# A pair's gates and v through memory in four transfers, the filter blocks at other places, seven filling matmuls for twelve

## What was changed

Three things change.

- Pairs 0 to 9 no longer go from `stage` to X3 in nine transfers (three images by three groups, shared by SP, POOL and at the end ACT). SP writes a pair to a DRAM tensor in one transfer, waits for it, and reads it back in three, one for each channel group. A staging slot is free once the write has landed. The last pair still goes directly in nine transfers: 2 on SP, 4 on ACT, 3 on POOL (before: 3 each). POOL issues transfers for the last pair only.
- The six filter blocks stand behind the last taps of (step, chunk) (1, 1), (2, 0), (2, 1), (3, 0), (3, 1), (4, 0); before they stood at (2, 0), (2, 2), (2, 4), (3, 0), (3, 2), (3, 4).
- The filling matmuls before the long convolution are 2 + 2 + 2 + 1 in place of 3 + 3 + 4 + 2.

```diff
+        tokens = nc.dram_tensor("token_rows", [SLOTS * POS, GROUPS * (ORDERS + 1) * DG], F32, kind="Internal").ap()
-        WARM_START, WARM_MOVE = 2, (3, 3, 4, 2)
+        WARM_START, WARM_MOVE = 2, (2, 2, 2, 1)
-        BLOCKS_AT = {(2 + n // 3, n % 3 * 2): [n] for n in range(ORDERS * GROUPS)}
+        BLOCKS_AT = {(1, 1): [0], (2, 0): [1], (2, 1): [2], (3, 0): [3], (3, 1): [4], (4, 0): [5]}
...
-                queue.wait_ge(moved[p % 4], 16 * sum(SP_PARTS[k] for k in range(p % 4, p + 1, 4)))
-                queue.wait_ge(moved_pool[p % 4], 16 * sum(POOL_PARTS[k] for k in range(p % 4, p + 1, 4)))
+                queue.wait_ge(written[p], 16)
...
-        POOL_PARTS = {p: 3 for p in range(len(PAIRS))}
-        ACT_PARTS = {len(PAIRS) - 2: 3, len(PAIRS) - 1: 3}
-        SP_PARTS = {p: len(PARTS) - POOL_PARTS.get(p, 0) - ACT_PARTS.get(p, 0) for p in range(len(PAIRS))}
+        LAST = len(PAIRS) - 1
+        SP_LAST, ACT_LAST, POOL_LAST = PARTS[:2], PARTS[2:6], PARTS[6:]
...
+        def write_rows(queue, p):
+            staged_both(queue, p)
+            dst = bass.AP(tokens.tensor, 2 * p * ROWS * ROW, [[ROW, ROWS], [ROWS * ROW, 2], [1, ROW]])
+            queue.dma_start(dst, staged(2 * p)[:, 0:2].rearrange("p t g a d -> p t (g a d)")).then_inc(written[p], 16)
+
+        def read_rows(queue, p):
+            queue.wait_ge(written[p], 16)
+            s0, n = 2 * p * TILE_IMAGES, 2 * TILE_IMAGES
+            if s0 + n > late_slots:
                 queue.wait_ge(toep_made, ORDERS * GROUPS)
+            for g in range(GROUPS):
+                src = bass.AP(tokens.tensor, s0 * POS * ROW + g * (ORDERS + 1) * DG,
+                              [[ROW, POS], [POS * ROW, n], [1, (ORDERS + 1) * DG]])
+                queue.dma_start(X3[g * POS:(g + 1) * POS, s0:s0 + n].rearrange("p b a d -> p b (a d)"),
+                                src).then_inc(moved, 16)
...
-            for p in range(len(PAIRS)):
-                move(sp, p, PARTS[:SP_PARTS[p]], moved[p % 4])
+            for p in range(LAST):
+                write_rows(sp, p)
+                read_rows(sp, p)
+            move_last(sp, SP_LAST, moved_last)
...
-                        if t % 2:
-                            move(pool, t // 2, PARTS[len(PARTS) - POOL_PARTS[t // 2]:], moved_pool[t // 2 % 4])
-            for p in range(DVE_SCALES // 2, len(PAIRS)):
-                move(pool, p, PARTS[len(PARTS) - POOL_PARTS[p]:], moved_pool[p % 4])
+            move_last(pool, POOL_LAST, moved_pool)
...
-            for p, n in ACT_PARTS.items():
-                move(act, p, PARTS[SP_PARTS[p]:SP_PARTS[p] + n], moved_act)
+            move_last(act, ACT_LAST, moved_act)
...
-            for k in (3, 0, 1, 2):
-                if k == (len(PAIRS) - 1) % 4:
-                    warm_up(WARM_MOVE[3])
-                pe.wait_ge(moved[k], 16 * sum(SP_PARTS[p] for p in range(k, len(PAIRS), 4)))
-            for k in range(4):
-                pe.wait_ge(moved_pool[k], 16 * sum(POOL_PARTS[p] for p in range(k, len(PAIRS), 4)))
-            pe.wait_ge(moved_act, 16 * sum(ACT_PARTS.values()))
+            pe.wait_ge(moved, 16 * GROUPS * LAST)
+            warm_up(WARM_MOVE[3])
+            pe.wait_ge(moved_last, 16 * len(SP_LAST))
+            pe.wait_ge(moved_pool, 16 * len(POOL_LAST))
+            pe.wait_ge(moved_act, 16 * len(ACT_LAST))
```

More of the change, by code:

```diff
@@ L200, in build @@
         vtok_ready = sem("vtok_ready")
-        moved = [sem(f"moved{k}") for k in range(4)]
-        moved_pool = [sem(f"moved_pool{k}") for k in range(4)]
+        written = [sem(f"written{p}") for p in range(TILES // 2)]
+        moved = sem("moved")
+        moved_last = sem("moved_last")
+        moved_pool = sem("moved_pool")
         moved_act = sem("moved_act")
@@ L305, in build, with staged_both @@
         PARTS = [(j, g) for j in range(TILE_IMAGES) for g in range(GROUPS)]
-        POOL_PARTS = {p: 3 for p in range(len(PAIRS))}
-        ACT_PARTS = {len(PAIRS) - 2: 3, len(PAIRS) - 1: 3}
-        SP_PARTS = {p: len(PARTS) - POOL_PARTS.get(p, 0) - ACT_PARTS.get(p, 0) for p in range(len(PAIRS))}
+        LAST = len(PAIRS) - 1
+        SP_LAST, ACT_LAST, POOL_LAST = PARTS[:2], PARTS[2:6], PARTS[6:]
         DVE_SCALES = STEPS[-2][0]
-        def move(queue, p, parts, signal):
+        def staged_both(queue, p):
             if 2 * p < DVE_SCALES:
@@ L318, in move, with move_last @@
             queue.wait_ge(vtok_ready, 2 * p + 2)
-            t0 = 2 * p
-            if TILE_IMAGES * (t0 + 2) > late_slots:
-                queue.wait_ge(toep_made, ORDERS * GROUPS)
+        ROW = GROUPS * (ORDERS + 1) * DG
+        def write_rows(queue, p):
[6 more added lines that the diff above has]
+            if s0 + n > late_slots:
+                queue.wait_ge(toep_made, ORDERS * GROUPS)
+            for g in range(GROUPS):
[3 more added lines that the diff above has]
+                                src).then_inc(moved, 16)
+        def move_last(queue, parts, signal):
+            staged_both(queue, LAST)
+            queue.wait_ge(toep_made, ORDERS * GROUPS)
+            t0 = 2 * LAST
             for j, g in parts:
```

## The computation

```python
h = concat(cls, patches @ proj_w.T + proj_b) + pos_embedding      # 64 x 37 x 192
u = layernorm(h)
z = conv3((u @ W_lin.T + b_lin).transpose(0, 2, 1)) + conv_b      # 576 channels
x0, x1, v = z[:, :192], z[:, 192:384], z[:, 384:] + u.T
f = h_param * (exp(alphas * t) + win_b); f = f / sum(abs(f), -2)
for i in range(2):
    v = v + softmax(x_i, axis=1) * (causal_conv(f[i], v) + Bmat[i] * v)
h = h + v + v @ W_out.T + b_out
h = h + fff(layernorm(h))                                         # a tree of depth 11
```

## Where the time went without the edit

| | before |
|---|---|
| median of 3 executions | 241.58 us (239.83 to 242.77) |
| the profiled execution's own time | 239.72 us |
| its span | 237.8 us |
| PE busy | 214.3 us (90%) |
| DVE busy | 154.6 us (65%) |
| ACT busy | 90.2 us (38%) |
| POOL busy | 72.6 us (31%) |
| mean granted TensorE clock | 0.964 of full |
| traffic of all queues | 23.40 MB, mean 98 GB/s |

### Its profile

How to read it: one execution, slowest core, us unless ns; L and a number is a source line. 1 busy time by engine, 2 the same in 40 slices (tenths; PEclk the granted TensorE clock), 3 DMA queues, 4 the chain that set the end, 5 groups by cost and what they waited for, 6 DMA issues and landing times.

```text
span 237.8 us, 3572 instructions
## 1 busy us (share of the span) xinstructions
PE 214.3 (90%) x1190; PEld 165.6 (70%) x1190; DVE 154.6 (65%) x426; ACT 90.2 (38%) x252; POOL 72.6 (31%) x105
## 2 busy tenths in 40 slices
PE   6899799999999999968867999999979999989564
PEld 3799578677677675424444449999958999877453
DVE  4258277667677668566798405666648877895933
ACT  2000323243559596774555100000027568724410
POOL 8220200202693573784675400000002222120900
PEclk9999999999999999997996799999999999999959
DMA  6999557663526112033133410000000000000415
GB/s 205 355 406 405 167 137 205 137 208 68 164 70 177 62 59 93 3 96 95 48 104 113 145 60 0 0 3 0 4 0 0 0 3 0 3 0 1 134 54 155
DMA packets 14602, 23.40 MB, mean 98 GB/s; under 512 B 3076, under 2 KB 10654, under 8 KB 14344
## 3 DMA queue, kind: packets, MB, share of 16 engines
q1 hardware_dynamic: 11196, 17.64, 23.9%
q10 hardware_dynamic: 1692, 3.32, 4.1%
q0 software_dynamic: 1696, 2.22, 3.4%
HBM read 14.93 MB, written 2.15 MB: 72 GB/s over the span
## 4 chain that ended last, share of the span: by engine, by line
PE 71%; DVE 10%; ACT 10%; issue 4%; DMA 3%; SPq 1%; DVEq 0%; ACTq 0%
PE bank L819 15%; PE bank L927 13%; PE bank L850 12%; PE bank L803 5%; PE bank L950 4%; ACT toep_sb L485 4%; DVE toep_sb L576 3%; PE bank L951 3%; PE bank L864 3%; DMA xbuf<-in_xT 3%; PE bank L942 3%; PE bank L831 2%; PE bank L987 2%; PE bank L962 2%; PE bank L961 2%
## 5 line engine op out<-in xcount | busy, mean ns | idle before, releaser
L611 DVE SCALAR_TENSOR_TENSOR zc<-bank,convw_sb,zc 128x432 f32<-128x432 f32 (+3 forms) x30 | 18.8, 628 | 28.4 <-ACT zc L471 28.3
L535 ACT COPY xbuf<-bank 64x120 f32<-64x120 f32 x66 | 16.5, 252 | 49.8 <-PE bank L942 48.6
L407 POOL TENSOR_SCALAR vareps<-mv 120x4 f32<-120x4 f32 (+1 forms) x12 | 2.9, 240 | 101.4 <-DVE mv L592 101.4
L927 PEld LDWEIGHTS bank<-X,toep_sb 120*120 120x120 f32 x256 | 31.3, 184 | 1.1 <-issue 0.5
L927 PE MATMUL bank<-X,toep_sb 120*120 120x128 f32 (+1 forms) x256 | 31.9, 289 | 0.0
L471 ACT ACTIVATE zc<-bank,convw_sb 128x444 f32<-128x444 f32 (+3 forms) x30 | 20.7, 699 | 29.1 <-PE bank L850 29.1
L850 PE MATMUL bank<-uTA,wlinA_sb 128*128 128x444 f32 (+3 forms) x60 | 27.3, 537 | 0.7 <-ACT uTB L454 0.7
L819 PE MATMUL bank<-wproj_sb,xbuf 128*120 128x192 f32 x144 | 26.7, 338 | 0.7 <-DMA xbuf<-in_xT 0.4
L426 POOL TENSOR_SCALAR stage<-stage,rsum 120x192 f32<-120x192 f32 x24 | 18.0, 759 | 29.1 <-DVE rsum L628 29.0
L819 PEld LDWEIGHTS bank<-wproj_sb,xbuf 128*120 128x120 f32 x144 | 24.0, 188 | 3.5 <-issue 1.9
L850 PE MATMUL bank<-uTB,wlinB_sb 128*128 128x444 f32 (+3 forms) x60 | 26.1, 517 | 0.0
(11 more groups left out here) (88 smaller groups left out, 363.9 us busy)
## 6 DMA issues: line engine op xcount, KB each, us to landing
toep_sb<-in_xT SPq DMA_DIRECT2D x10, 360.0 KB, 9.5
xbuf<-in_xT ACTq DMA_DIRECT2D x8, 360.0 KB, 5.0
X<-stage SPq DMA_DIRECT2D x45, 60.0 KB
toep_sb<-filter_rows SPq DMA_DIRECT2D x3, 793.8 KB
X<-filter_rows SPq DMA_DIRECT2D x3, 793.8 KB
out_rows<-h SPq DMA_DIRECT2D x11, 180.0 KB, 2.2
xbuf<-in_xT SPq DMA_DIRECT2D x4, 360.0 KB, 6.8
X<-stage POOLq DMA_DIRECT2D x24, 60.0 KB, 2.4
```

The costliest lines, as they stand in the source:

```text
L535: nc.scalar.copy(dst.rearrange("p (j l) -> p j l", j=TILE_IMAGES), src[:, g]).then_inc(vT_copied, 1)
L611: nc.vector.scalar_tensor_tensor(dst[:, :, 1:SEQ], src[:, :, 0:SEQ - 1], convw_sb[0:m, c, 1:2], dst[:, :, 1:SEQ], ALU.mult, ALU.add).then_ ...
L927: ins = mm(y_block(n)[:, :, j:j + wide], toep[i][:, d, :], X3[:, 0:IMAGES, ORDERS, d:d + wide], start=True, stop=True)
```

## Measured

The edit cost 1.3% of the run time.

The changed kernel takes 243.28 us (median of 20 executions, 242.44 to 245.19), the kernel before 240.69 us (20 executions, 238.41 to 242.77). The ratio is 1.013, 95% interval 1.0102 to 1.0158: slower by 1.3%, under the 2% that count as "slower" but clear of the measurement.

What follows compares the result with a forecast made beforehand. Twelve filling matmuls, not the moves, were taken to bound the stretch before the long convolution. Fewer fillings gave 3.5 us and moved filter blocks 2 us: 5.5 us off 241.58, so 236.1 us, range 232.0 to 240.5.

Steps and rivals of the forecast that it cites:

- My sum: Whole kernel: 3.5 us from fillings and moves plus 2 us from filter blocks, 5.5 us off 241.58, giving 236.1 us.
- the 3.3 to 4.3 that I expected: Between last turn and long convolution: gain in us from seven fillings, with all moves landed at 138 to 139 us.
- all has landed at 138 to 139 us: Ahead of the long convolution: estimated last landing of the moves, which should bound the stretch once TensorE finishes at 137.4 us.
- two landings of about 2.3 us in turn: Pair 9 through memory: a write and then reads, each landing in about 2.3 us, instead of one landing.
- SP issues far fewer transfers: Moves ahead of the convolution: fewer issues on SP, counted towards all having landed at 138 to 139 us.
- the rival: SP falls behind on pairs 8 and 9, landing 142 us, convolution starts at lower clock: 241.5 us; within 2% had 0.43.
- The filling, not the moving, bounds this stretch before: Last turn to convolution: twelve fillings take 11.95 us without a gap; the moves' traffic ends 3.3 us before the convolution.
- Of the blocks I expected 2 us: Step 3 and start of step 4: one filter block of two leaves the chain, less a little, about 2 us.

## Afterwards

### Why the prediction was wrong

I predicted 236.1 us (232.0 to 240.5), faster; the kernel took 243.28 us, against 240.69 us before.

**The main cause.** Sending a pair's gates and v through memory costs 8.8 us. With all pairs moved directly, and the filter blocks and the seven fillings left as the change has them, the kernel takes 234.49 us; with the change whole, 243.28 us. My sum had left 0.7 to 1.7 us for it (5 us for five fillings, less the 3.3 to 4.3 that I expected). On the chain of waits the last landing ahead of the long convolution goes from 137.11 us to 143.96 us.

**The step that failed** is the estimate that "all has landed at 138 to 139 us", made of "two landings of about 2.3 us in turn", so 4.6 us for pair 9. From the issue of its write to the landing of its reads pair 9 took 11.4 us, and its write went out 4.7 us after the pair was finished. The step is wrong in three ways.

- *Size.* The 2.3 us were read from transfers of 60 KB. A pair's write has 540 KB, and the last three took 4.43, 5.03 and 5.93 us; the reads of pair 9 landed 4.67 us after their last issue. Three earlier pairs, with little beside them, took 8.5 to 8.7 us from the issue of the write to the landing of the reads: that is the length of the two landings themselves. The Trainium skill, page "DMA: Bandwidth & Descriptors", section "Anatomy of one DMA — SWDGE (gpsimd) path", gives a transfer as about 2.0 us plus its bytes by 436 GB/s. By that page 552,960 bytes would take 3.3 us, an estimate for the write. The shortest write measured here took 3.6 us (issued by SP, where the page's fit is for GpSimd), so the page comes near the undisturbed case, and the measured 4.4 to 5.9 us decide.
- *Order.* SP writes a pair, waits for the landing, issues three reads, and only then comes to the next pair, 6.1 to 6.3 us a pair at the end (writes issued at 120.25, 126.31, 132.58 us). Pairs 8, 9 and 10 are finished at 123.9, 127.9 and 132.4 us, faster than that. So pair 9's write went out 4.7 us late. I had counted that SP issues far fewer transfers; what counts is the waits between them. With the next write issued ahead of the reads, and nothing else changed, pair 9 had landed 13.4 us after it was finished, not 16.1, and the time fell by 3.2 us, to 240.07 us.
- *Volume.* Even so the last landing of the reads, at 139.79 us, is 2.7 us behind the last one of direct transfers (137.11 us). Every byte moves twice while the pairs finish fastest: 246 against 118 GB/s from 119 to 131 us, and the reads of pair 9 then took 7.08 us from their last issue. With the 8.6 us of an undisturbed pair, pair 9 would have landed at about 136.5 us in the changed kernel (an estimate, 127.9 + 8.6), ahead of the last direct landing; order added 4.7 us to that and the other traffic 2.8 us. With pair 9 alone through memory (240.66 us) the same way took 9.9 us, so fewer pairs beside it shorten it.

**The follow-on cost: the clock.** After its fillings TensorE idled 8.1 us, from 135.9 to 144.0 us. The granted clock fell to 0.50 (1.2 GHz of 2.4), the one filling behind the wait took 2.08 us, and the convolution 32.98 us in place of 31.79. With nine more fillings it was 31.79 us again, though the time fell by only 0.6 us; in the profile of that run the fillings ended 1.5 us behind the last landing. Cleaner: with pairs 8 to 10 direct and TensorE idle twice, 1.39 and 1.12 us, the convolution took 34.52 us; with three more fillings and no idle stretch, 32.01 us, and the time fell from 238.23 to 237.07 us. The Trainium skill, page "TensorE: Matmul & The Clock Gate", section "Part 1: The HAM clock gate", says that the throttled state is the default and activity releases it; the trace agrees, with 0.50 after the idle stretch and 1.00 from 149 us on, when the convolution had kept TensorE busy. My sum had no term for it; I had put it only into the rival.

**What was right.** "The filling, not the moving, bounds this stretch before": yes. With direct moves and seven fillings, the time from the last turn to the convolution falls from 12.0 to 9.4 us (127.98 to 137.39), 2.6 us, where I had 3.5. The five fillings that went were worth 4.35 us there (12.02 less 7.67), not 5: the first fillings run at a granted clock of 0.50 and the later ones at 1.00, so 1.0 us each was a mean of two kinds. TensorE then waits 1.74 us for the last landing. Of the blocks I expected 2 us: in the profiles of the seven kernels with the blocks at the new places the last turn ends 1.2 to 3.6 us sooner than before (2.3 us with direct moves, 1.2 in the changed kernel). The clock differs between these profiles (mean 0.86 from 107 to 119 us before and in the changed kernel, 1.00 with direct moves), and no run moved the blocks alone, so their share is not exact. Together the two gains were there: 6.2 us by the medians without the way through memory (240.69 to 234.49 us).

**The other side.** The rival that I named (SP falls behind on pairs 8 and 9, the idle TensorE starts at a lower clock, 241.5 us) is what happened, except that the moved blocks did gain. I had the last landing there at 142 us; it came at 143.96. I priced that landing no later than the start of the convolution before, and so even the rival came out no slower than before. At 1.3% slower the outcome counts as "within 2%", to which I gave 0.43, but it lies on the slow side and past my range.

### What to carry to other kernels

A move in fewer transfers is not a shorter move: size the landing of a transfer from one of its own size, and draw the queue's program as a line of time for the items that finish last, with every wait in it. A queue that waits for its own write before it looks at the next finished item hands its delay on; issue the next write first, or keep the direct way for the last items, whose latency nobody hides. And filling matmuls cut so far that they end well ahead of the landing can be paid with a low clock at the start of the work behind: here 8.1 us without work were, and two stretches of 1.39 and 1.12 us, though one of 1.74 us was not.

### What the runs showed of the hardware that was not expected

- Issuing one direct 60 KB transfer keeps SP for about 0.80 us (six in 4.82 us), while three reads of 180 KB from memory took 1.13 us together in the kernel after. With the next write issued just ahead of them, the three took 2.64 us. SP's time to issue was itself a delay: where pair 9 alone went through memory, 4.82 us for pair 8 held up its write.
- A round trip of one pair through memory, 540 KB written and read back in three, took 8.5 to 8.7 us with little beside it, and 11.4 and 13.4 us among the transfers of its neighbours; the nine direct transfers of 60 KB on three queues had the last pair in place 5.9 us after it was finished (131.2 to 137.1 us, with every pair direct).
- Two idle stretches of 1.39 and 1.12 us with one filling between them were followed by half clock (0.50 from 139 us), while with every pair direct one idle stretch of 1.74 us, behind seven fillings in a row, was not. Windows of that kernel:

```profile
137.00:139.00 2.00, 1.61 (x13) 1.61 (x14) 0.00 (x0) 0.00 (x0) 0.00 (x0) 1.00 0.04 8
139.00:141.00 2.00, 2.00 (x19) 1.96 (x18) 1.33 (x2) 0.00 (x0) 0.00 (x0) 1.00 0.00 0
```

These are single profiles; I did not look for what decides it.
